# A 64-step recurrence taken four times at a time, with the first overflow layer in three passes, and the star pass's band of allowed keys added by VectorE

## The chip, the core and the metric
The kernel runs on one core of a Trainium2 chip, as one program. The metric is the time of one execution in device microseconds; lower is better. The five compute queues of the core matter here: TensorE (PE, with its weight loads PEld), VectorE (DVE), ScalarE (ACT), GpSimd (POOL) and SyncE (SP), which issues most of the DMAs. They run side by side and wait for one another through semaphores.

## What is computed
The input x has 64 sequences of 64 times and 256 features. Two residual layers follow one another:

```python
x = x + _L0_ffn_ref(_L0_cond_ref(x, cond, ...), ...)   # star attention, then masked attention
x = x + _L1_ffn_ref(_L1_cond_ref(x, cond, ...), ...)   # recurrence, then experts
# star attention: each time attends to its neighbours and to one key made of cond
K = jnp.concatenate([akb, k_shift], axis=3)            # k_shift: keys of t-1, t, t+1
alphas = jax.nn.softmax(jnp.einsum('blhd,blhjd->blhj', q, K) / sqrt(64), axis=-1)
# recurrence, over 64 times
next_h = jnp.tanh(prev_h @ Wh + xw)
# experts: the first 320 tokens of each expert, and a dense MLP for those that overflow
out = y_tok + (relu(xf @ ow1 + ob1) @ ow2 + ob2) * (1.0 - vmask)
```

Keys outside the band (times t−1, t, t+1, and the key of cond) have no weight: the kernel computes all 64x65 scores of a head and puts −1e30 on those that are not allowed. The dense MLP for overflowing tokens (256 to 1024 to 256) is computed for every token, since only at the end of the recurrence is it known which ones overflow.

## The kernel before
The program is a row of blocks; at the end of each, all engines meet.

**Star pass** (`star_pass`, 43 to 621 us). 16 groups of four sequences; in a group u = 0, 1 is a pair of sequences, `half` = 0, 1 eight of the 16 heads. `scores(g, u)` on TensorE writes for each half two band matmuls (identity times band in bf16, L470) into the PSUM tile `score`, which set it, and 16 calls of 64x64 blocks of q and k (L477), which add to it. `top(g, u, half)` on VectorE takes the row maximum from `score` (L645) and writes `score` minus maximum to `prob` in SBUF (L651); ScalarE takes exp (L758), VectorE sums (L657, L659), GpSimd normalises (`pkey`, L836), TensorE transposes, ScalarE copies that to `probT` (L764), and TensorE's `attend` uses it. The order on TensorE is written out in `step(g)`: scores of (g, 1), values, weights, the projections of group g+1 with `attend` between, the output projection, scores of (g+1, 0), then `masked_qk`, which waits for `yT_lo`. On VectorE `y_low(g, half)` stands behind `top(g+1, 0, half)`. A group takes 34.9 us (from 331.97 to 366.88 by the starts of `acondT`, L672).

**Recurrence** (`recurrence`, 901.5 to 1188.25 us). A pair is two times. `inputs` (L1470) puts x·Wx of a pair into the PSUM tile `ph` in fp32, `step` (L1482) adds h·Wh for one time, ScalarE's tanh (L1572) makes the next h. Since a step waits for the tanh of the step before, TensorE's other work is laid between steps: `mlp_up` (first overflow layer, L1495, in fp32), `rows_and_logits` (L1504, L1506) and `mlp_down` (second layer, L1514 to L1516: three passes of fp32r with high and low parts). An fp32 matmul call is two instructions, an fp32r one a single. VectorE adds the bias and takes relu (`hidden`, L1600), ScalarE copies its high part (`split`, L1566), VectorE the rest (`low`, L1613); `out` (L1619) adds the residual and fills the one tile `y`, which SP stores (L1445); `out` of a pair waits for the store of the one before. 26 of the 32 pairs (`MAIN`) have their overflow layers here, the last six in the next block. At the start SP loads `ow2`, the residual rows (4 MB) and the weights of two experts (L1435 to L1644); GpSimd adds the bias to the rows (L1457).

**Experts** (`experts`, from 1188.25 us). The six late pairs run beside 32 scatters that GpSimd issues (L1752, 1197 to 1239 us); then eight experts. The second expert's first copy is at 1257 us.

## Time and profile before

| what | before |
|---|---|
| timed runs, median (lowest, highest) | 1420.05 us (1418.36, 1432.81) |
| the profiled execution's own time, its span | 1416.53 us, 1414.7 us |
| busy share PE, PEld, DVE, ACT, POOL | 90%, 83%, 53%, 33%, 22% |
| star pass, group | 16 groups of 34.9 us |
| recurrence | 286.7 us; a pair 9.74 us |
| first `out` of the recurrence, its second | 926.3, 944.8 us |
| DMA from 903 to 945 us | 9.74 MB, 232 GB/s |
| store of `y`: last packet after `out` ended | 2.4 us |

The page divides the span into stretches and gives for each the busy time of every engine. The timeline gives one instruction or a merged run per row: start, duration, engine, line, what it writes and reads; in brackets how long the engine was idle before it and who released it. Matmuls overlap, so what one costs is the distance to the next start. PEclk is the TensorE clock granted, as a share of full speed (1.00 is 2.4 GHz, 0.50 is 1.2 GHz).

### The profile page before, as it was taken

To read this page: it belongs to the slowest core of one execution; us is meant where nothing else is said; L and a number is where in the kernel's file an instruction comes from. 1 tells how busy PE (TensorE), PEld (TensorE's weight loads), DVE (VectorE), ACT (ScalarE), POOL (GpSimd) and SP (SyncE) were. 2 spreads that over 40 slices of the span, in tenths; PEclk is the share of its full clock that TensorE was granted. 3 is DMA by queue.
4 is the path that set the end of the run, shared out by engine and by line. 5 is a ranking of instruction groups with operands and counts; after the bars stand their busy time and mean duration, and the time that the engine had idled before them with its cause. 6 is when DMAs were issued, how large, how long until landed. Compare 5 with 4: busy or idle time off the path is not lost. (4 is left out here: it accounts for less than half of the span.)

```text
span 1414.7 us, 43893 instructions
## 1 busy us (share of the span) xinstructions
PE 1277.8 (90%) x17602; PEld 1179.7 (83%) x17602; DVE 746.8 (53%) x1589; ACT 467.9 (33%) x966; POOL 306.4 (22%) x556
## 2 busy tenths in 40 slices
PE   6699999999999999853999999889999998979886
PEld 4599999999999999743777777789999997978886
DVE  3655555555555555442566666234444443557774
ACT  2233333333333333312344444211221222145452
POOL 0011111111111111111222222060000002745453
PEclk9899999999999999966999999899999999989998
DMA  7111111111111110025654543570000001345430
GB/s 250 41 33 34 32 32 32 32 32 32 32 32 32 32 32 25 27 56 106 155 129 100 130 105 84 111 184 11 15 13 13 15 12 49 119 117 175 151 110 28
DMA packets 95389, 97.24 MB, mean 69 GB/s; under 512 B 21506, under 2 KB 88836, under 8 KB 95136
## 3 DMA queue, kind: packets, MB, share of 16 engines
q1 hardware_dynamic: 90624, 86.79, 23.6%
q0 software_dynamic: 3584, 8.99, 2.0%
q8 instruction: 45, 0.74, 0.2%
q10 hardware_dynamic: 1120, 0.59, 0.2%
q14 instruction: 16, 0.13, 0.0%
HBM read 63.88 MB, written 32.79 MB: 68 GB/s over the span
## 5 line engine op out<-in xcount | busy, mean ns | idle before, releaser
L836 POOL TENSOR_TENSOR pkey<-prob,sm 128x256 f32<-128x256 f32 x128 | 74.6, 614 | 453.2 <-DVE sm L659 453.2
L1495 PE MATMUL pm<-h,ow 128*128 128x128 f32 x832 | 98.6, 277 | 0.0
L1495 PEld LDWEIGHTS pm<-h,ow 128*128 128x128 f32 x832 | 95.0, 192 | 0.0
L1600 DVE TENSOR_SCALAR ohid<-pm,ob 128x128 f32<-128x128 f32 x208 | 58.3, 344 | 41.7 <-PE pm L1495 41.4
L1572 ACT ACTIVATE h<-ph,rb 128x64 f32<-128x64 f32 x128 | 34.5, 314 | 127.4 <-PE ph L1482 127.2
L1353 ACT COPY mprobT<-mps 128x512 f32<-128x512 f32 x64 | 37.5, 585 | 116.4 <-PE mps L1196 116.3
L645 DVE TENSOR_REDUCE mx<-score 128x8 f32<-128x528 f32 x64 | 44.7, 699 | 56.2 <-PE score L477 56.2
L1138 POOL TENSOR_TENSOR rq<-q_pad,rq_one 16x40 f32<-16x40 f32 x128 | 32.0, 250 | 185.6 <-PE mps L1179 158.4
L1482 PE MATMUL ph<-h,wh 128*128 128x64 f32 x512 | 66.5, 274 | 0.4 <-ACT h L1572 0.4
L1514 PE MATMUL py<-w_hi,hid_lo 128*128 128x256 f32 x208 | 61.9, 298 | 4.9 <-DVE hid_lo L1613 4.9
L1482 PEld LDWEIGHTS ph<-h,wh 128*128 128x128 f32 x512 | 64.1, 197 | 0.6 <-ACT h L1572 0.6
L1285 DVE TENSOR_REDUCE mmx<-mps 128x8 f32<-128x512 f32 x64 | 48.1, 752 | 26.4 <-PE mps L1179 25.8
L1979 DVE TENSOR_TENSOR hid_lo<-fv,hid_hi 128x320 fp32r<-128x320 f32 x64 | 56.8, 896 | 6.2 <-ACT hid_hi L1888 3.9
L1515 PE MATMUL py<-w_lo,hid_hi 128*128 128x256 f32 x208 | 59.6, 286 | 0.0
L1516 PE MATMUL py<-w_hi,hid_hi 128*128 128x256 f32 x208 | 59.5, 286 | 0.0
L1842 PE MATMUL pyo<-w_hi,hid_lo 128*128 128x256 f32 (+1 forms) x192 | 57.6, 300 | 0.0
L1566 ACT CAST hid_hi<-ohid 128x1024 fp32r<-128x1024 f32 x26 | 27.2, 1046 | 90.3 <-PE py L1516 88.0
L1843 PE MATMUL pyo<-w_lo,hid_hi 128*128 128x256 f32 (+1 forms) x192 | 56.6, 295 | 0.0
L1844 PE MATMUL pyo<-w_hi,hid_hi 128*128 128x256 f32 (+1 forms) x192 | 56.3, 293 | 0.0
L1321 DVE TENSOR_TENSOR x<-mps,xb 128x256 f32<-128x256 f32 x32 | 13.6, 424 | 79.7 <-PE mps L1253 77.0
L1462 POOL COPY x1T<-h 128x256 f32 x6 | 2.4, 400 | 243.8 <-ACT h L1572 243.8
L1826 PE MATMUL phid<-xeT_hi,ew_lo 128*128 128x320 f32 x128 | 41.2, 322 | 14.9 <-DVE fv L1960 13.2
(326 smaller groups left out, 4157.1 us busy)
## 6 DMA issues: line engine op xcount, KB each, us to landing
fk<-in_L_ffn_w SPq DMA_DIRECT2D x16, 1024.0 KB
v_half<-fv_d SPq DMA_DIRECT2D x32, 272.0 KB, 4.2
fv_d<-x1T SPq DMA_DIRECT2D x16, 272.0 KB
xrow<-in_x SPq DMA_DIRECT2D x16, 256.0 KB, 2.7
fq_d<-x1T SPq DMA_DIRECT2D x32, 128.0 KB
fk_d<-x1T SPq DMA_DIRECT2D x32, 128.0 KB
mxrow<-in_x SPq DMA_DIRECT2D x16, 256.0 KB, 4.4
x_d<-x SPq DMA_DIRECT2D x32, 128.0 KB, 3.2
```

What stands on the lines that cost most here:

```text
L836: m = pool.tensor_tensor(pkey[:, SPB * half:SPB * half + SPB, q], prob[u][:, half, q, :, 1 - q:1 - q + L], bc(sm[u][:, half, q], [P, SPB, ...
L1285: dve.tensor_reduce(mx[:, half], score[:, half], X, ALU.max).then_inc(S["max_done"], 1)
L1482: ins = pe.matmul(ph[u][m][:, par * B:(par + 1) * B], wh[:, k, m * P:(m + 1) * P], src[:, k, o:o + B], start=False, stop=True, skip_group_ ...
L1495: m = pe.matmul(pm[half][:, n * P:(n + 1) * P], ow1[:, k, f * P:(f + 1) * P], h[u][:, k], start=(k == 0), stop=(k == KT - 1))
L1514: pe.matmul(py[:, 0:D], hid_lo[:, f], ow2_hi[:, f], start=(f == 0), stop=False)
L1515: pe.matmul(py[:, 0:D], hid_hi[:, f], ow2_lo[:, f], start=False, stop=False)
L1516: m = pe.matmul(py[:, 0:D], hid_hi[:, f], ow2_hi[:, f], start=False, stop=(f == FT - 1))
L1600: dve.tensor_scalar(hid[:, f], pm[half][:, n * P:(n + 1) * P], ob1[:, f:f + 1], 0.0, ALU.add, ALU.max).then_inc(mlp["hid_done"], 1)
L1842: pe.matmul(out, lo, w2_hi[:, f], start=(f == 0), stop=False)
L1843: pe.matmul(out, hi, w2_lo[:, f], start=False, stop=False)
L1844: m = pe.matmul(out, hi, w2_hi[:, f], start=False, stop=(f == FT - 1))
L1979: dve.tensor_tensor(hT_lo[:, f], hT[:, f], hT_hi[:, f].bitcast(F32), ALU.subtract).then_inc(S["hid_lo"], 1)
```

## The change
Star pass: the band matmuls are gone, `score` is cleared once by VectorE, the score matmuls set it. `top` first adds the band from the constants into `prob`, then takes the maximum from `prob` and subtracts in place. TensorE waits for the add (`copied`) instead of the subtract, and the waits for q and k stand before the transposes.

Recurrence: a quad is four times. h is kept for four times; `inputs` has 256 columns. ScalarE and VectorE split h of a quad into `h_hi` and `h_lo`, GpSimd and VectorE split `ow1` once, and `mlp_up` runs as three fp32r passes over 256 columns, in two halves behind steps 0 and 1. Rows and `mlp_down` stand behind steps 2 and 3; `mlp_down` is for the quad two before. Buffers move: h, `hid` and `ow2` lie in room that expert 1's weights and the rows take later, so SP loads expert 1 in the next block.

```diff
--- before.py
+++ after.py
-            def scores(g, u):
+            def keys_waits(g):
 
                 pe.wait_ge(S["q_done"], g * 4 + 4)
                 pe.wait_ge(S["k_done"], g * 4 + 4)
                 pe.wait_ge(S["ak_set"], g + 1)
-                at_least(pe, S["sub_done"], g * 4 + 2 * u)
+                at_least(pe, S["copied"], g * 4)
+
+            def scores(g, u):
+
                 for half in range(2):
-                    for q in range(2):
-                        pe.matmul(score[:, half, q, 0:SPB * W0], ident_h[:], band_h[:, q].rearrange("p n w -> p (n w)"),
-                                  start=True, stop=True)
                     for n in range(SPB):
...
                                 m = pe.matmul(score[o:o + 64, half, q, n * W0:n * W0 + L + 1],
                                               qT[r, p, u * P + q * L:u * P + (q + 1) * L],
-                                              kT[r, p, u, q * (L + 1):(q + 1) * (L + 1)], start=False, stop=True,
-                                              skip_group_check=True, tile_position=(64 * a, o))
+                                              kT[r, p, u, q * (L + 1):(q + 1) * (L + 1)], start=True, stop=True,
+                                              tile_position=(64 * a, o))
                     m.then_inc(S["s_ps"], 1)
...
             turn_x(1)
+            keys_waits(0)
+            pe.wait_ge(S["score_zero"], 1)
             scores(0, 0)
+            pe.wait_ge(S["copied"], 2)
             pe.wait_ge(S["xT_lo"], 2)
...
                 through_wo(g, 0)
                 turn_cond(g, not more)
+                if more:
+                    keys_waits(g + 1)
                 if ahead(g, 2):
                     turn_x(g + 2)
                 if more:
...
-                for u in range(2):
-                    masked_v(g, u)
+                masked_v(g, 0)
+                if more:
+                    pe.wait_ge(S["copied"], g * 4 + 6)
+                masked_v(g, 1)
...
             def top(g, u, half):
 
                 dve.wait_ge(S["s_ps"], g * 4 + (2 * u + half + 1))
-                dve.tensor_reduce(mx[:, half], slots(half), X, ALU.max).then_inc(S["max_done"], 1)
-                dve.wait_ge(S["max_done"], g * 4 + (2 * u + half + 1))
                 if u == 1:
                     at_least(dve, S["acond_done"], g * 2)
                 else:
                     at_least(dve, S["acond_done"], g * 2 - 1)
-                dve.tensor_tensor(prob[u][:, half], slots(half), bc(mx[:, half], [P, 2, SPB, W0]),
-                                  ALU.subtract).then_inc(S["sub_done"], 1)
+                band = const("band").rearrange("p (q w) -> p q w", q=2).unsqueeze(2).broadcast_to([P, 2, SPB, W0])
+                part = prob[u][:, half]
+                dve.tensor_tensor(part, slots(half), band, ALU.add).then_inc(S["copied"], 1)
+                dve.wait_ge(S["copied"], g * 4 + (2 * u + half + 1))
+                dve.tensor_reduce(mx[:, half], part, X, ALU.max).then_inc(S["max_done"], 1)
+                dve.wait_ge(S["max_done"], g * 4 + (2 * u + half + 1))
+                dve.tensor_tensor(part, part, bc(mx[:, half], [P, 2, SPB, W0]), ALU.subtract).then_inc(S["sub_done"], 1)
...
+            dve.memset(score[:], 0.0).then_inc(S["score_zero"], 1)
             x_low(0)
...
-    ow2 = sbuf(c, "ow2", [P, FT, D])
+    ow2 = cut(h_rows.rearrange("p j d -> p (j d)"), STEPS2 * (D + 1) - FT * D, (FT, D))
-    h = [sbuf(c, f"h{u}", [P, KT, 2 * B]) for u in range(2)]
-    hid = sbuf(c, "ohid", [P, FT, P])
+    h = [cut(ew_room, 4096 + 2048 + u * KT * 4 * B, (KT, 4 * B)) for u in range(2)]
+    h_hi, h_lo = (sbuf(c, n, [P, KT, 4 * B], F32R) for n in ("h_hi", "h_lo"))
+    hid = cut(ew_room, 4096, (FT, 2 * P))
+    hid_hi, hid_lo = (part[:, :, 0:2 * P] for part in hid_parts)
+    ow1_hi, ow1_lo = w1_parts
...
-        for e in range(2):
-            load_expert(nc, sp, t, e, ew1[e], ew2[e], eb1[e], e_loaded[e])
+        load_expert(nc, sp, t, 0, ew1[0], ew2[0], eb1[0], e_loaded[0])
...
+        pool.wait_ge(start_loaded, 96)
+        pool.tensor_copy(ow1_hi[:], ow1[:]).then_inc(S["ow1_hi_done"], 1)
         pool.wait_ge(S["rest_loaded"], 64)
...
-        def inputs(j, u):
+        def inputs(n, u):
             for m in range(KT):
                 for k in range(KT):
-                    pe.matmul(ph[u][m][:, 0:P], wx[:, k, m * P:(m + 1) * P],
-                              x1T[:, k, bass.ds(j * 2, 2)].rearrange("p t b -> p (t b)"),
+                    pe.matmul(ph[u][m][:, 0:4 * B], wx[:, k, m * P:(m + 1) * P],
+                              x1T[:, k, bass.ds(n * 4, 4)].rearrange("p t b -> p (t b)"),
                               start=(k == 0), stop=(k == KT - 1), skip_group_check=True)
...
-        def mlp_up(j, u):
-
-            pe.wait_ge(S["h_done"], j * 4 + 4)
-            pe.wait_ge(mlp["hid_done"], j * 8)
-            for half in range(2):
-                for n in range(4):
+        def mlp_up(n, half):
+
+            pe.wait_ge(S["split_lo"], n + 1)
+            for i in (2 * half, 2 * half + 1):
+                if not isinstance(n, int) or n * 16 + 4 * i > 4:
+                    pe.wait_ge(mlp["hid_done"], n * 16 + (4 * i - 4))
+                for m in range(2):
+                    f = 2 * i + m
+                    out, cols = pm[i % 2][:, m * 2 * P:(m + 1) * 2 * P], slice(f * P, (f + 1) * P)
                     for k in range(KT):
-                        f = 4 * half + n
-                        m = pe.matmul(pm[half][:, n * P:(n + 1) * P], ow1[:, k, f * P:(f + 1) * P], h[u][:, k],
-                                      start=(k == 0), stop=(k == KT - 1))
-                m.then_inc(mlp["hid_ps"], 1)
-
-        def rows_and_logits(j, u):
-            pe.wait_ge(S["h_done"], j * 4 + 4)
-            pe.wait_ge(S["row_done"], j)
-            pe.wait_ge(S["logit_done"], j)
+                        pe.matmul(out, ow1_lo[:, k, cols], h_hi[:, k], start=(k == 0), stop=False)
+                        pe.matmul(out, ow1_hi[:, k, cols], h_lo[:, k], start=False, stop=False)
+                        ins = pe.matmul(out, ow1_hi[:, k, cols], h_hi[:, k], start=False, stop=(k == KT - 1))
+                ins.then_inc(mlp["hid_ps"], 1)
...
+        def quad(n, u, up=True, down=True):
+
+            inputs(n, u)
+            for i in range(4):
+                step(n, u, i)
+                if i < 2 and up:
+                    mlp_up(n - 1, i)
+                if i >= 2:
+                    rows_and_logits(n - 1, 1 - u, i - 2)
+                    if down:
+                        mlp_down(n - 2, i - 2)
...
-        pair(1, 1, True)
+        for i in range(4):
+            step(0, 0, i, i == 0)
+        quad(1, 1, down=False)
...
-                pair(n * 2 + u, u)
+                quad(n * 2 + u, u)
+        quad(QMAIN - 1, 0)
+        quad(QMAIN, 1)
+        quad(QMAIN + 1, 0, up=False)
+        quad(QMAIN + 2, 1, up=False, down=False)
+        for i in range(2):
+            rows_and_logits(QUADS - 1, 1, i)
...
-            act.wait_ge(mlp["hid_done"], j * 8 + 8)
-            act.wait_ge(mlp["y_ps"], j)
-            act.copy(hid_hi, hid[:]).then_inc(mlp["hi_done"], 1)
...
+        def split(n):
+
+            for half in range(2):
+                act.wait_ge(mlp["hid_done"], n * 16 + (8 * half + 8))
+                if not isinstance(n, int) or n > 0:
+                    act.wait_ge(mlp["y_ps"], n * 2)
+                part = slice(4 * half, 4 * half + 4)
+                act.copy(hid_hi[:, part], hid[:, part]).then_inc(mlp["hi_done"], 1)
...
+        def state_high(n, u):
+
+            act.wait_ge(S["h_done"], n * 8 + 8)
+            if not isinstance(n, int) or n > 0:
+                act.wait_ge(mlp["hid_ps"], n * 4)
+            act.copy(h_hi[:], h[u]).then_inc(S["split_hi"], 1)
+
+        def quad(n, u, wide=True, narrow=True):
+
+            if wide:
+                split(n - 2)
+            for i in range(4):
+                tanh(n, u, i)
+            if narrow:
+                state_high(n, u)
...
+        for i in range(4):
+            tanh(0, 0, i)
+            if i == 1:
+                act.wait_ge(S["rest_loaded"], 64)
+                act.copy(ow2_hi[:], ow2).then_inc(S["ow2_hi_done"], 1)
+        state_high(0, 0)
...
+        act.wait_ge(S["kept"], 1)
...
+                dve.wait_ge(mlp["lo_done"], n * 2)
+            for i in range(4):
+                dve.wait_ge(mlp["hid_ps"], n * 4 + (i + 1))
+                for m in range(2):
+                    f = 2 * i + m
+                    dve.tensor_scalar(hid[:, f], pm[i % 2][:, m * 2 * P:(m + 1) * 2 * P], ob1[:, f:f + 1], 0.0,
+                                      ALU.add, ALU.max).then_inc(mlp["hid_done"], 2)
+
+        def state_low(n, u):
+            dve.wait_ge(S["split_hi"], n + 1)
+            dve.tensor_tensor(h_lo[:], h[u], h_hi[:].bitcast(F32), ALU.subtract).then_inc(S["split_lo"], 1)
...
+        def out(n, i):
+            j = n * 2 + i
             dve.wait_ge(mlp["y_ps"], j + 1)
-            dve.wait_ge(mlp["stored"], j * 32)
+            if not isinstance(j, int) or j > 0:
+                dve.wait_ge(mlp["stored"], j * 32)
             dve.wait_ge(S["base_done"], j + 1)
             dve.tensor_tensor(y[:], py[:, 0:D], x1_rows[:, bass.ds(j, 1)].rearrange("p a d -> p (a d)"),
                               ALU.add).then_inc(mlp["y_done"], 1)
...
+        def quad(n, u, up=True, down=True):
+            if down:
+                low(n - 2)
+            if up:
+                hidden(n - 1)
+            for i in range(2):
+                rows(n - 1, i)
+                if down:
+                    out(n - 2, i)
+            if up is not None and (not isinstance(n, int) or n < QMAIN):
+                state_low(n, u)
+
+        dve.wait_ge(S["ow1_hi_done"], 1)
+        dve.tensor_tensor(ow1_lo[:], ow1[:], ow1_hi[:].bitcast(F32), ALU.subtract).then_inc(S["ow1_lo_done"], 1)
         dve.wait_ge(S["rest_loaded"], 64)
...
@@ -1683,6 +1738,7 @@
     def _(sp):
         sp.dma_start(b2.rearrange("p e d -> p (e d)"),
                      t["L1_ffn_b2"].rearrange("e d -> (e d)").partition_broadcast(P)).then_inc(S["b2_loaded"], 16)
+        load_expert(nc, sp, t, 1, ew1[1], ew2[1], eb1[1], e_loaded[1])
```

VectorE in the star pass, in the piece that makes `yT_lo` of a group; before:

```order
L677 TENSOR_TENSOR xT_lo<-bankD,xT_hi 128x512
L645 TENSOR_REDUCE mx<-score 128x8
L651 TENSOR_TENSOR prob<-score,mx 128x528
L682 SCALAR_TENSOR_TENSOR yT_lo<-bankA,bo,yT_hi 128x256
L645 TENSOR_REDUCE mx<-score 128x8
L651 TENSOR_TENSOR prob<-score,mx 128x528
L682 SCALAR_TENSOR_TENSOR yT_lo<-bankB,bo,yT_hi 128x256
```

And now (line numbers are those of the changed kernel):

```order
L684 TENSOR_TENSOR xT_lo<-bankD,xT_hi 128x512
L655 TENSOR_TENSOR prob<-score,consts 128x528
L657 TENSOR_REDUCE mx<-prob 128x8
L659 TENSOR_TENSOR prob<-prob,mx 128x528
L689 SCALAR_TENSOR_TENSOR yT_lo<-bankA,bo,yT_hi 128x256
L655 TENSOR_TENSOR prob<-score,consts 128x528
L657 TENSOR_REDUCE mx<-prob 128x8
L659 TENSOR_TENSOR prob<-prob,mx 128x528
L689 SCALAR_TENSOR_TENSOR yT_lo<-bankB,bo,yT_hi 128x256
```

One instruction more stands ahead of each `yT_lo`, and the maximum no longer reads PSUM.

TensorE in the recurrence, from the inputs to the second step; before:

```order
L1470 MATMUL ph<-x1T,sims 128x128
L1470 ISA
L1470 MATMUL ph<-x1T,sims 128x128 x3
L1479 REGISTER_ALU
L1482 MATMUL ph<-h,wh 128x64 x4
L1489 REGISTER_ALU
L1490 REGISTER_ALU
L1495 MATMUL pm<-h,ow 128x128 x16
L1479 REGISTER_ALU
```

And now, up to the first of the 24 instructions between steps 0 and 1:

```order
L1534 MATMUL py<-w_hi,hid_hi 128x256
L1479 ISA
L1479 MATMUL ph<-x1T,sims 128x256
L1479 ISA
L1479 MATMUL ph<-x1T,sims 128x256 x3
L1488 REGISTER_ALU
L1491 MATMUL ph<-fk,wh 128x64 x4
L1501 ISA
L1506 MATMUL pm<-h_hi,ew_lo 128x256
```

The 16 calls in fp32 (32 instructions) have become 24 instructions with high and low parts and twice the columns, and the same number follows step 1.

VectorE in the recurrence, now, behind the loop, where full quads are written out: one quad, from its `low` (L1651) to its `h_lo` (`fk` is the room of h and hid, `fq` of rows):

```order
L1651 TENSOR_TENSOR hid_lo<-fk,hid_hi 128x4x256 x2
L1630 TENSOR_SCALAR fk<-pm,ob 128x256 x8
L1640 COPY fq<-prow 128x256
L1641 TENSOR_TENSOR logits<-prow,rbias 128x8
L1659 TENSOR_TENSOR oy<-py,fv 128x256
L1640 COPY fq<-prow 128x256
L1641 TENSOR_TENSOR logits<-prow,rbias 128x8
L1659 TENSOR_TENSOR oy<-py,fv 128x256
L1635 TENSOR_TENSOR h_lo<-fk,h_hi 128x512
```

`h_lo` stands behind the second `oy` of the quad, and `hid_lo` of the next quad behind `h_lo`.

## Rows read from the trace of the kernel before

**Rows 1.** Busy time by stretch: stretch, us, busy us (instructions) by engine, PEclk, DMA, GB/s

```profile
43.00:610.00 567.00, 547.35 (x7924) 511.52 (x7927) 298.15 (x525) 199.58 (x410) 98.32 (x256) 0.98 0.10 31
903.00:909.00 6.00, 5.60 (x27) 5.41 (x27) 0.00 (x0) 1.25 (x4) 0.00 (x0) 0.50 0.90 230
944.00:947.00 3.00, 0.53 (x2) 0.56 (x3) 2.09 (x5) 0.00 (x0) 0.00 (x0) 0.50 0.10 23
```

**Rows 2.** Timeline (start, duration, ...) of TensorE: one pair of the recurrence

```profile
999.99 1.05 PE L1470 MATMUL ph<-x1T,sims 128*128 x8
1000.87 1.00 PE L1482 MATMUL ph<-h,wh 128*128 128x64 f32 x8
1001.71 3.79 PE L1495 MATMUL pm<-h,ow 128*128 128x128 f32 x32
1005.34 1.00 PE L1482 MATMUL ph<-h,wh 128*128 128x64 f32 x8
...
1006.77 0.36 PE L1514 MATMUL py<-w_hi,hid_lo 128*128 128x256 f32 x1
...
1009.73 0.49 PE L1470 MATMUL ph<-x1T,sims 128*128 x3
```

**Rows 3.** Timeline of TensorE in one group of the star pass

```profile
339.52 0.36 PE L438 MATMUL bankD<-yT_hi,wy_lo 128*128 128x256 f32 x1 [0.48 <-DVE yT_lo L682]
...
343.88 0.40 PE L470 MATMUL score<-band_h,ident_h 128*128 128x264 bf16 x2
344.21 0.70 PE L477 MATMUL score<-kT,qT 64*64 64x65 f32 x32
344.84 0.40 PE L470 MATMUL score<-band_h,ident_h 128*128 128x264 bf16 x2
...
350.81 0.36 PE L438 MATMUL bankD<-xT_hi,wq_lo 128*128 128x256 f32 x1
```

**Rows 4.** Timeline of ScalarE and VectorE in the same pair as rows 2

```profile
1000.24 1.05 ACT L1566 CAST hid_hi<-ohid 128x1024 fp32r<-128x1024 f32 x1 [3.28 <-PE py L1516]
1001.69 0.54 ACT L1572 ACTIVATE h<-ph,rb 128x64 f32<-128x64 f32 x2 [0.41 <-PE ph L1482]
1001.39 1.22 DVE L1613 TENSOR_TENSOR hid_lo<-ohid,hid_hi 128x1024 fp32r<-128x1024 f32 x1 [0.50 <-ACT hid_hi L1566]
```

**Rows 5.** Timeline of ScalarE, VectorE and TensorE at the recurrence's start

```profile
911.34 1.90 ACT L1577 CAST w_hi<-ow 128x2048 fp32r<-128x2048 f32 x1 [3.03 <-DMA ob<-in_L_ffn_ob]
944.77 0.42 DVE L1619 TENSOR_TENSOR oy<-py,fv 128x256 f32<-128x256 f32 x1 [11.38 <-DMA out<-oy]
946.47 0.55 PE L1514 MATMUL py<-w_hi,hid_lo 128*128 128x256 f32 x1 [3.98 <-DVE hid_lo L1613]
```

**Rows 6.** Timeline: the last step of the recurrence and the next block's first instruction

```profile
1185.06 1.08 PE L1482 MATMUL ph<-h,wh 128*128 128x64 f32 x8
...
1188.25 0.35 SPq L1684 DMA_DIRECT2D fv<-in_L_ffn_b  x1
```

**Rows 7.** Timeline of VectorE in the group of rows 3

```profile
333.75 0.69 DVE L645 TENSOR_REDUCE mx<-score 128x8 f32<-128x528 f32 x1
...
335.87 0.70 DVE L645 TENSOR_REDUCE mx<-score 128x8 f32<-128x528 f32 x1
336.60 0.71 DVE L651 TENSOR_TENSOR prob<-score,mx 128x528 f32<-128x528 f32 x1
338.79 0.48 DVE L682 SCALAR_TENSOR_TENSOR yT_lo<-bankB,bo,yT_hi 128x256 fp32r<-128x256 f32 x1 [1.48 <-ACT yT_hi L776]
...
350.06 0.65 DVE L657 TENSOR_REDUCE sm<-prob 128x8 f32<-128x528 f32 x1
```

**Rows 8.** Timeline of ScalarE in the same group: the two exps

```profile
348.49 1.21 ACT L758 ACTIVATE prob<-prob 128x528 f32<-128x528 f32 x2
```

**Rows 9.** Timeline: GpSimd in the star pass, VectorE beside GpSimd's adds

```profile
350.31 2.33 POOL L836 TENSOR_TENSOR pkey<-prob,sm 128x256 f32<-128x256 f32 x4 [6.99 <-DVE sm L659]
...
918.88 1.80 DVE L1613 TENSOR_TENSOR hid_lo<-ohid,hid_hi 128x1024 fp32r<-128x1024 f32 x1 [0.78 <-ACT hid_hi L1566]
```

184 lines of the change are left out of this document (77 added, 107 removed).

## The prediction

> **What bounds the kernel now.** I read the busy time by stretch first. In the star pass TensorE is busy 547 of 567 us, VectorE 298 [rows 1]. So TensorE's queue is the path there: an instruction taken from it counts in full until something it waits for comes too late, and one given to VectorE is free until TensorE waits for its result. Then the timelines, for what TensorE pays per piece and where it stands.
>
> Recurrence, one pair of times, by distances between starts [rows 2]: input matmuls 0.88 us (999.99 to 1000.87), a step of 8 instructions 0.84, first overflow layer (32 instructions) 3.63, a step 0.84, transposes and logits 0.59 (up to 1006.77), second overflow layer (24 instructions of 256 columns) 2.96. The sum is 9.74 us and no row in it has an idle time: TensorE is the path here too.
>
> Star pass: a group takes TensorE about 34.9 us, with two waits that matter: 0.48 us before the first masked projection, for `yT_lo` of VectorE, and a gap ahead of 350.81, for `probT` of ScalarE [rows 3].
>
> **The change, recurrence.** Per quad (two pairs) the first layer becomes 8 x 2 x 3 = 48 instructions of 128x256 instead of 64 of 128x128. The form is the second layer's, so 24 of them take 2.96 us [rows 2] and a quad 5.92 instead of 7.26: −1.34. Input matmuls halve in number and double in columns: 1.76 either way. Steps, rows, logits and second layer stay. Quad: 1.76 + 4 x 0.84 + 5.92 + 2 x 0.59 + 2 x 2.96 = 18.14 us, against 19.48.
>
> Does TensorE wait anywhere? Count from the start of a quad's inputs. Step 0 ends at 2.6; then the first layer wants `h_lo` of the quad before. VectorE has `out` ahead of it, over 0.90 after the inputs start (1001.39 less 0.50 idle, [rows 2, 4]); the subtract of 512 elements takes under 0.8 (1024 take 1.22): ready by 1.7, slack 0.9. ScalarE's two `split` copies (1.05 each, first at 0.25) are over at 2.3, the tanh of step 0 is due at 2.5 [rows 4]. `low`, twice 1.22, ends near 4.1, when the first result of the first layer comes at 4.2. Each step's tanh (over 1.36 after the step starts, [rows 2, 4]) lies under 3 us of first or second layer. Stores of `y` follow each other by 4.4 us at the closest instead of 9.7. So nothing waits. The cover is thinnest at `h_lo`: late by 1.5 us, 0.6 us per quad would show.
>
> Twelve quads run in full (2 to 13): 12 x 1.34 = −16.1. The two ends, apart:
> - Start. ScalarE waits for `ow2` until 911.34 and copies it for 1.90 us before it takes up tanh again [rows 5]. Before, TensorE ran the first layer of pair 0 meanwhile; now steps 2 and 3 of quad 0 and all of the first layer stand behind that copy, and step 3 starts at about 913.9. The granted clock was 0.50 from 903 to 909, and 0.50 again at 944 to 947, after TensorE had waited 4 us [rows 1, 5]. With TensorE idle from 911 to 914 I take half clock until about 920.7 (step 1.7, inputs 3.5, step 1.7). The rest of quad 1, 2 x 2.96 + 3 x 0.84 + 2 x 0.59, is 9.6: quad 2 starts at 930.3. GpSimd's copy to `ow1_hi` and VectorE's `ow1_lo` lie in the 10 us before the copy of `ow2` ends; it would take double my guess of 3 to 5 us and 2.3 us to show.
> - A stall that goes. `out` of pair 1 waited 11.38 us for the store before it, queued behind the weights of two experts; TensorE waited 3.98 us, then ran most of a second layer at half clock [rows 5]: 6 us in all. Now one expert (2 MB) loads after the recurrence, and the first `out` comes at about 944 instead of 926. I count the stall as gone.
> - Tail. 930.3 + 12 x 18.14 = 1148.0. Quad 14, without first layer, has steps 0 and 1 bare at 1.41 each: 13.3. Quad 15 up to its last step: 6.0. So the last step starts at 1167.3, before at 1185.06; from there to the next block 3.2 us passed [rows 6], now 3.5, since two groups of rows and a wider copy follow. The next block starts at 1170.8 instead of 1188.25: gain 17.4 us.
>
> The moved load of expert 1 costs nothing: SP issues it at the block's start, its first late store comes 20 us later, the scatters on GpSimd's queue end 50 us later, and its reader is the first copy for the second expert, 69 us in. If it held the stores up by 5 us, they would still end under the scatters.
>
> **The change, star pass.** Removed: two band matmuls per half. The scores of a half start 0.33 us after its band and take 0.63 [rows 3]: minus 0.33 per half, 0.65 per pair of halves, twice per group. Added: one VectorE add per half, ahead of the maximum. Steps that depend on one another follow by 0.73 (335.87 to 336.60); for the maximum, now read from SBUF, I take the sum's 0.65, so 0.69; the subtract 0.70 [rows 7]. A half ends 2.12 after its start. The two places:
> - Scores of the next group (u = 0). VectorE starts at 333.75 as before (it has just finished `xT_lo`). First half over at 335.87, `yT_lo` of bank A 0.48, second half over at 338.3, `yT_lo` of bank B from 338.23. It started at 338.79 before, after 1.48 us idle for ScalarE [rows 7]; with TensorE earlier, ScalarE is there at 338.15. TensorE gains 0.56 of 0.65.
> - Scores of the same group (u = 1). VectorE's second subtract ends 0.78 + 4.16 = 4.94 after the scores begin, exp takes another 0.7, and from there TensorE resumes 1.11 later (349.70 to 350.81, [rows 3, 8]): 6.77 against 6.93 (343.88 to 350.81). TensorE gains 0.16; the rest turns into wait.
> Sum: 15 x 0.56 + 16 x 0.16 = 11.0 us. Clearing `score` once lies under the first transposes.
>
> Bounds. If each of the six VectorE steps costs 0.1 more, the star pass loses 5 us (0.6 off both gains); if 0.05 less, it gains 17. In the recurrence 24 instructions may go at 0.12 throughout (−2 us), and the clock at the start is worth −3 to +5.
>
> On contention: a VectorE subtract of 1024 elements took 1.80 instead of 1.22 us while GpSimd was adding [rows 9]. The Trainium skill, SBUF — State Buffer, section "Who interferes with whom", says that a VectorE instruction with two SBUF inputs and a GpSimd instruction that reads SBUF block each other; the new subtract is one. The trace: GpSimd takes up `pkey` at 350.31 [rows 9], after the `sm` that follows the subtracts, which end at 348.3. Within a turn they do not meet, and the sum takes nothing for it.
>
> On precision passes, the rows give 5.92 / 7.26 = 0.82. The Trainium skill, FP8 and Floating Point Precision, section "TensorE Precision Notes", counts fp32 as four passes; three of four would be 0.75, or −1.8 us per quad. The sum goes by the rows.
>
> **The sum.** 1414.7 − 17.4 − 11.0 = 1386.3 us of span. The profiled execution took 1416.5, the median of the timed runs is 1420.05; carried over, 1420.05 − 28.4 = 1391.6.
>
> **The rivals.**
> - VectorE becomes the bound of the star pass: all it adds (0.68 x 4 = 2.7 us per group) lies on TensorE's path against 1.3 removed, +1.4 x 16 = +22; less 17 for the recurrence: 1425, slower. It decides from 1.1 us per group net. Against it: the 1.48 us of idle [rows 7]. Chance 0.05.
> - The removed matmuls count in full: 31 x 0.65 = −20, 1382.6. It asks for VectorE steps shorter from SBUF, and for ScalarE to follow. Chance 0.13.
> - A new wait in the quad: `h_lo` 1.5 us late, say since `out` ahead of it waits for the store of its neighbour. 12 x 0.6 = +7: 1399. Chance 0.1.
> - The blocking does meet the subtracts, 0.6 us for two per group: +19, 1411. Chance 0.04.
> - The store stall stays, or the clock is low for longer: +5 to +6, 1397. Chance 0.08.
> - Three passes run no faster than the old ones (0.15 us an instruction): the quads save nothing, 1408. Chance 0.03.
>
> **How the numbers follow.** The forecast itself, 1385 to 1397, has 0.57. The range 1379 to 1405 adds the full gain of the star pass and one new wait, and leaves out the bound, the blocking, the slow passes and sums of good bounds. A measurement of this kernel can tell about 1% from no change, here 1405.9 us: faster by over 1% 0.87, within 1% 0.09, slower 0.04.
>
> **What would show it.** A distance of 18.1 us between every second `out`; the first `out` near 944 without a wait of TensorE behind it; granted clock 1.0 from about 920; the recurrence about 17 us shorter. In the star pass a group of about 34.2 us instead of 34.9, with TensorE's wait for `yT_lo` near 0.6 and the one for `probT` near 0.75. If the group stays at 34.9 or grows, my VectorE prices are wrong; if the quad is over 18.4, I missed a wait.

## The result, and the profile of the changed kernel

| what | before | changed |
|---|---|---|
| timed runs, median of 20 (lowest, highest) | 1423.88 us (1416.02, 1432.81) | 1412.40 us (1398.27, 1424.80) |
| ratio of the times, 95% interval | | 0.9907 (0.9886 to 0.9929) |
| the profiled execution's own time, its span | 1416.53 us, 1414.7 us | 1414.01 us, 1412.2 us |
| first to last `acondT` of the star pass | 522.6 us | 517.2 us |
| recurrence (first transpose of cond to the next block's first DMA issue) | 286.7 us | 278.8 us |

The change gains 11.5 us by the medians (0.8%), where 28.4 were forecast. The ratios here and below leave out runs over 1.5% above the fastest of their kernel, which are three of the changed kernel's 20; with these three it would be 0.992. In the two profiled executions the difference is only 2.5 us:

| stretch | before | changed | difference | forecast |
|---|---|---|---|---|
| start to the first `acondT` | 87.7 | 90.0 | +2.3 | 0 |
| star pass from there, 15 groups | 522.6 | 517.2 | −5.4 | −11.0 |
| last `acondT` to the recurrence | 291.2 | 297.2 | +6.0 | 0 |
| recurrence | 286.7 | 278.8 | −7.9 | −17.4 |
| experts to the end of the span | 226.4 | 228.9 | +2.5 | 0 |

The busy times of the changed kernel by stretch answer to [rows 1]:

```profile
43.00:610.00 567.00, 526.74 (x7817) 502.57 (x7818) 343.22 (x592) 205.22 (x411) 99.09 (x256) 0.98 0.10 31
...
935.00:940.00 5.00, 0.00 (x0) 0.00 (x0) 5.00 (x1) 0.00 (x0) 5.00 (x8) 0.70 0.82 235
940.00:945.00 5.00, 2.89 (x13) 2.90 (x14) 4.23 (x3) 0.00 (x0) 1.41 (x3) 0.50 0.00 0
```

In the star pass TensorE has lost 20 us of busy time, VectorE has gained 45, and TensorE now idles 40 us instead of 20. The second row is the surprise: from 935 to 940 us, inside the recurrence, TensorE does nothing, and VectorE is busy all five microseconds with a single instruction, while GpSimd runs eight.

The timeline at that place (start, duration, engine, line):

```profile
929.09 12.33 POOL L1468 TENSOR_TENSOR fv<-fv,ob 128x256 f32 x18
...
930.86 0.62 ACT L1594 CAST h_hi<-fk 128x512 fp32r<-128x512 f32 x1
...
931.51 10.45 DVE L1635 TENSOR_TENSOR h_lo<-fk,h_hi 128x512 fp32r<-128x512 f32 x1
...
941.88 1.21 DVE L1651 TENSOR_TENSOR hid_lo<-fk,hid_hi 128x1024 fp32r<-128x1024 f32 x1
...
942.11 0.57 PE L1506 MATMUL pm<-h_hi,ew_lo 128*128 128x256 f32 x1 [8.39 <-DVE h_lo L1635]
```

`h_lo` of quad 1 subtracts 512 elements and takes 10.45 us. GpSimd's run of bias adds (18 in this row) ends at 941.42, `h_lo` half a microsecond later. TensorE waits 8.39 us for it and then runs at half clock (0.50 from 940 to 945): the 24 instructions from 942.11 to 947.33 take 5.22 us instead of 2.88. All 13 `h_lo` of the program, by source line:

```profile
L1635 DVE TENSOR_TENSOR h_lo<-fk,h_hi x13: 681/681/10451, 918.9 to 1139.3; 128x512 fp32r<-128x512 f32 x13
...
  PE pm L1506: 8.4, 1
```

Minimum and median are 0.68 us; one took 10.45, the only one for which TensorE waited. The first `out` comes at 955.9 instead of the 944 forecast.

A quad in steady state and the last steps, in TensorE's timeline, answer to [rows 2, 6]:

```profile
977.71 1.89 PE L1479 MATMUL ph<-x1T,sims 128*128 x8
979.44 1.00 PE L1491 MATMUL ph<-fk,wh 128*128 128x64 f32 x8
983.14 1.00 PE L1491 MATMUL ph<-fk,wh 128*128 128x64 f32 x8
986.84 1.00 PE L1491 MATMUL ph<-fk,wh 128*128 128x64 f32 x8
987.67 0.39 PE L1519 MATMUL prow<-consts,fk 128*128 128x128 f32 x2
...
1177.92 1.08 PE L1491 MATMUL ph<-fk,wh 128*128 128x64 f32 x8
...
1180.26 0.41 PE L1519 MATMUL prow<-consts,fk 128*128 128x128 f32 x2 [0.68 <-DVE logits L1641]
...
1181.69 0.41 PE L1519 MATMUL prow<-consts,fk 128*128 128x128 f32 x2 [0.68 <-DVE logits L1641]
```

Inputs to step 0: 1.73 us. Step to step: 3.70, twice, so 24 instructions of the first layer take 2.87 to 2.89. The inputs of the next quad stand at 995.61: a quad takes 17.90 us. At the end two groups of rows wait 0.68 us each for VectorE.

The star pass, timeline of the same group as [rows 3, 7, 8]:

```profile
333.74 0.70 DVE L655 TENSOR_TENSOR prob<-score,consts 128x528 f32<-128x528 f32 x1
334.47 0.70 DVE L657 TENSOR_REDUCE mx<-prob 128x8 f32<-128x528 f32 x1
335.21 0.71 DVE L659 TENSOR_TENSOR prob<-prob,mx 128x528 f32<-128x528 f32 x1
...
338.32 0.48 DVE L689 SCALAR_TENSOR_TENSOR yT_lo<-bankB,bo,yT_hi 128x256 fp32r<-128x256 f32 x1
...
339.05 0.36 PE L435 MATMUL bankD<-yT_hi,wy_lo 128*128 128x256 f32 x1 [0.76 <-DVE yT_lo L689]
...
343.56 1.16 PE L474 MATMUL score<-kT,qT 64*64 64x65 f32 x64
344.42 0.71 DVE L655 TENSOR_TENSOR prob<-score,consts 128x528 f32<-128x528 f32 x1 [3.87 <-PE score L474]
...
348.00 0.71 DVE L659 TENSOR_TENSOR prob<-prob,mx 128x528 f32<-128x528 f32 x1
...
348.74 0.65 ACT L766 ACTIVATE prob<-prob 128x528 f32<-128x528 f32 x1 [0.71 <-DVE prob L659]
349.29 0.57 ACT L772 COPY probT<-bankA 128x512 f32<-128x512 f32 x1
...
350.49 0.36 PE L435 MATMUL bankD<-xT_hi,wq_lo 128*128 128x256 f32 x1 [0.89 <-ACT probT L772]
```

The maximum takes 0.70 us from SBUF as it did from PSUM, so a VectorE step costs 0.74, not 0.69. TensorE waits 0.76 us for `yT_lo` and 0.89 for `probT`. The second wait has a detour in it: `probT` is not held up by its own data but stands on ScalarE behind an exp that waits 0.71 us for VectorE's third instruction.

### The profile page after: what moved, and what is told of

It is laid out like the page before. It is cut to its first block and busy times, and to the rows that moved or that the text cites. A ratio compares the mean times of both kernels' runs of the same rounds, so it can differ in the third digit from the quotient of the medians.

```text
span 1412.2 us, 42761 instructions
## 1 busy us (share of the span) xinstructions
PE 1245.8 (88%) x17138; PEld 1153.3 (82%) x17138; DVE 793.0 (56%) x1559; ACT 479.8 (34%) x979; POOL 307.2 (22%) x554
## 5 line engine op out<-in xcount | busy, mean ns | idle before, releaser
L1586 ACT ACTIVATE fk<-ph,rb 128x64 f32<-128x64 f32 x128 | 34.5, 315 | 170.1 <-PE ph L1491 170.0
L655 DVE TENSOR_TENSOR prob<-score,consts 128x528 f32<-128x528 f32 x64 | 44.8, 700 | 54.7 <-PE score L474 54.7
L1491 PEld LDWEIGHTS ph<-fk,wh 128*128 128x128 f32 x512 | 65.3, 195 | 7.2 <-ACT fk L1586 6.2
L1491 PE MATMUL ph<-fk,wh 128*128 128x64 f32 x512 | 66.4, 274 | 5.3 <-ACT fk L1586 5.3
L1630 DVE TENSOR_SCALAR fk<-pm,ob 128x256 f32<-128x256 f32 x104 | 45.6, 479 | 43.6 <-PE pm L1508 43.6
L1506 PE MATMUL pm<-h_hi,ew_lo 128*128 128x256 f32 x208 | 61.5, 295 | 8.4 <-DVE h_lo L1635 8.4
L1507 PE MATMUL pm<-h_lo,ew_hi 128*128 128x256 f32 x208 | 59.1, 284 | 0.0
L1508 PE MATMUL pm<-h_hi,ew_hi 128*128 128x256 f32 x208 | 59.1, 284 | 0.0
L766 ACT ACTIVATE prob<-prob 128x528 f32<-128x528 f32 x64 | 41.8, 653 | 40.5 <-DVE prob L659 40.5
```

Of the source, the lines that this page charges most:

```text
L1491: ins = pe.matmul(ph[u][m][:, i * B:(i + 1) * B], wh[:, k, m * P:(m + 1) * P], src[:, k, o:o + B], start=False, stop=True, skip_group_chec ...
L1506: pe.matmul(out, ow1_lo[:, k, cols], h_hi[:, k], start=(k == 0), stop=False)
L1507: pe.matmul(out, ow1_hi[:, k, cols], h_lo[:, k], start=False, stop=False)
L1508: ins = pe.matmul(out, ow1_hi[:, k, cols], h_hi[:, k], start=False, stop=(k == KT - 1))
```

## The experiments

Times are medians; ratios are to the kernel before, measured beside it. "h_lo" is that of quad 1.

| kernel | us | ratio (95%) | star pass | h_lo | recurrence |
|---|---|---|---|---|---|
| star_only | 1420.1 | 0.9988 (0.9971 to 1.0005) | 517.2 | – | 287.7 |
| quads_only | 1417.7 | 0.9946 (0.9915 to 0.9976) | 522.9 | 10.32 | 279.9 |
| paced_adds | 1399.1 | 0.9859 (0.9818 to 0.9900) | 517.2 | 0.69 | 266.0 |
| gap_adds | 1400.1 | 0.9825 (0.9778 to 0.9872) | 517.3 | 0.72 | 270.5 |
| no_adds, one execution | 1403.3 | – | 517.3 | 0.69 | 266.6 |
| late_load | 1411.5 | 0.9936 (0.9903 to 0.9970) | 517.1 | 0.74 | 270.9 |
| late_load_again, one execution | 1420.9 | – | 517.2 | 8.85 | 282.9 |
| no_band | 1394.4 | 0.9778 (0.9731 to 0.9825) | 500.1 | 9.22 | 283.2 |
| exp_behind | 1397.8 | 0.9814 (0.9770 to 0.9858) | 499.5 | 9.57 | 282.7 |
| sub_behind | 1409.7 | 0.9888 (0.9840 to 0.9936) | 513.5 | 10.37 | 278.2 |
| all_three | 1385.6 | 0.9734 (0.9689 to 0.9779) | 496.0 | 0.69 | 271.8 |
| all_four | 1378.7 | 0.9700 (0.9664 to 0.9735) | 495.5 | 0.69 | 264.9 |

### The two halves of the change apart

star_only is the kernel before with the star pass of the change:

```diff
-                dve.tensor_reduce(mx[:, half], slots(half), X, ALU.max).then_inc(S["max_done"], 1)
+                dve.tensor_tensor(part, slots(half), band, ALU.add).then_inc(S["copied"], 1)
+                dve.tensor_reduce(mx[:, half], part, X, ALU.max).then_inc(S["max_done"], 1)
```

> The star pass of the change with the recurrence of the kernel before. Theory (VectorE's third instruction per half takes back most of what the removed band matmuls give): a group takes 34.57 us as in the changed kernel instead of 34.91, the first attend starts 2.3 us later, the star pass from first to last acondT takes 517 us instead of 523, and the whole gains 3 us: the ratio to the kernel before lies at 0.998. Rival (the star change is worth the 11 us forecast, and something outside it hid this): ratio 0.992, a group at 34.2. Second rival (it costs, by a lower clock in the blocks behind it): ratio over 1.002.

quads_only is the other half, the kernel before with the changed recurrence:

```diff
-        def mlp_up(j, u):
+        def mlp_up(n, half):
+            pe.wait_ge(S["split_lo"], n + 1)
...
```

> The recurrence of the change with the star pass of the kernel before. Theory (a quad is as fast as forecast or faster, 17.90 us by the distance of every second out, and the loss is one long h_lo at the start, while GpSimd adds the bias rows): h_lo of the second quad takes several us up to when GpSimd's adds end, first out near 955, the recurrence takes 279 us against 286.7, ratio 0.994. Rival (the loss comes from the star change's new order of work): no long h_lo here, first out near 945, the recurrence 268 us, ratio 0.987.

`acondT` of star_only by its line, and VectorE's timeline of quads_only:

```profile
L678 DVE TENSOR_TENSOR acondT<-bankC,consts x16: 424/425/426, 89.8 to 607.0; 128x256 f32<-128x256 f32 x16
```

```profile
936.83 10.32 DVE L1628 TENSOR_TENSOR h_lo<-fk,h_hi 128x512 fp32r<-128x512 f32 x1
```

The star change alone is worth nothing that can be measured (its interval holds 1), the quads 0.5%, and the long `h_lo` belongs to them. Together they make the 0.9% of the whole within their intervals.

### What holds h_lo up

paced_adds lets GpSimd add the bias to two rows per quad:

```diff
-        for n in range(4):
-            pool.wait_ge(x1_loaded[n], 32)
-            with pool.Fori(n * CHUNK, (n + 1) * CHUNK) as j:
...
+        def add_rows(n):
+            pool.wait_ge(S["h_done"], n * 8 + 4)
+            for i in range(2):
...
```

> The changed kernel, but GpSimd adds the bias to two rows per quad, each pair of rows after the second step of its quad, instead of to all 32 rows in one run. Theory (VectorE's subtract of two operands in SBUF stands still while GpSimd's adds follow each other without a gap): h_lo of the second quad takes 0.7 us instead of 10.45, TensorE's 8.4 us of waiting and the 5 us at half clock behind it go, first out near 944, recurrence 268 us instead of 278.8, 10 to 11 us off the whole. Rival (it is the DMA traffic of the weights that holds VectorE up, 235 GB/s until 940): h_lo stays long until 940, first out near 955, the time stays.

```profile
929.21 0.69 DVE L1641 TENSOR_TENSOR h_lo<-fk,h_hi 128x512 fp32r<-128x512 f32 x1
```

```profile
925.00:930.00 5.00, 5.00 (x43) 4.85 (x42) 2.91 (x9) 2.51 (x6) 0.00 (x0) 1.00 1.16 208
```

0.69 us, and the recurrence is 12.8 us shorter than in the changed kernel (278.8 to 266.0). 10.9 of them come at this place (28.92 to 17.98 us from inputs to inputs), 1.5 from a lower clock near the end that this execution was spared (see below). The transfers run at 208 GB/s (the last number of the row above) while `h_lo` takes its 0.69 us, so it is not the traffic. no_adds says the same with the work left out:

```diff
-                pool.tensor_tensor(row, row, ob2[:], ALU.add).then_inc(S["base_done"], 1)
+                pool.tensor_tensor(spare[:, bass.ds(j, 1)], ob2[:, 0:1], ob2[:, 0:1], ALU.add).then_inc(S["base_done"], 1)
```

> The changed kernel, but in place of each bias add of 256 columns GpSimd adds one column into a spare tile, so that the rows lack their bias (this part of the computation is left out). The DMA traffic is the same. Theory (it is the adds that hold VectorE up): h_lo of the second quad 0.7 us, first out near 943, recurrence 266 to 268 us. Rival (traffic): h_lo near 10 us.

`h_lo` 0.69 us, recurrence 266.6.

gap_adds keeps the adds in one run but lets each wait for the one before:

```diff
                 pool.tensor_tensor(row, row, ob2[:], ALU.add).then_inc(S["base_done"], 1)
+                pool.wait_ge(S["base_done"], j + 1)
```

> The changed kernel; GpSimd waits for its own add of a bias row before it starts the next, so that the adds no longer overlap; they stay in one run. Theory A (VectorE is kept out because the next add has always asked before the one running ends): with a gap between two adds h_lo gets in after one add, takes 0.7 to 1.5 us, TensorE's 8.4 us of waiting goes, and the time is that of the kernel with paced adds, 1399. Theory B (GpSimd wins whenever both ask, gap or not, and VectorE gets in only where GpSimd stops): h_lo lasts until the last add again, later than before since the adds take longer, and the time is 1412 or more.

GpSimd and VectorE in its timeline:

```profile
927.16 0.72 POOL L1468 TENSOR_TENSOR fv<-fv,ob 128x256 f32 x1 [0.41 <-POOL fv L1468]
928.29 0.73 POOL L1468 TENSOR_TENSOR fv<-fv,ob 128x256 f32 x1 [0.41 <-POOL fv L1468]
```

```profile
927.72 0.72 DVE L1636 TENSOR_TENSOR h_lo<-fk,h_hi 128x512 fp32r<-128x512 f32 x1
```

With a gap of 0.41 us between adds VectorE gets in: 0.72 us, in the one execution that was profiled. Theory B is refuted by it. Theory A fits (without the gap the adds start every 0.68 us and take 0.73), but is not the whole answer, as the meetings below show.

late_load moves expert 0's weights behind the eighth store:

```diff
-        load_expert(nc, sp, t, 0, ew1[0], ew2[0], eb1[0], e_loaded[0])
-        with sp.Fori(0, MAIN) as j:
+        with sp.Fori(0, 8) as j:
...
+        load_expert(nc, sp, t, 0, ew1[0], ew2[0], eb1[0], e_loaded[0])
+        with sp.Fori(8, MAIN) as j:
```

> The changed kernel; the weights of expert 0 (2 MB) are loaded behind the eighth store of y instead of at the start of the recurrence. Theory (GpSimd's adds hold VectorE up, the transfers do not): h_lo of the second quad still takes 8 to 11 us while the weights are not in flight, first out near 955, the time is that of the changed kernel within 0.5%. Rival (the traffic of the weights holds VectorE up): h_lo 0.7 us, first out near 945, 10 us faster.

> The kernel of late_load once more, for a second profile: in the first one h_lo of the second quad took 0.74 us, while the median of its runs was that of the changed kernel. Theory (whether VectorE gets in between GpSimd's adds depends on when it asks, run by run): h_lo is either short, with a time near 1400, or lasts until the adds end, with a time of 1410 or more, and DMA traffic at that point decides nothing. Rival (without the weights in flight h_lo is always short): h_lo 0.7 us again and a time near 1402.

The first profile went against the theory: `h_lo` took 0.74 us in an execution of 1403.0 us, though the median of the runs stayed at 1411.5. In the timeline of that profile GpSimd's adds are no longer 0.68 us apart; six take 6.60 us, since VectorE now takes its turn:

```profile
929.18 6.60 POOL L1473 TENSOR_TENSOR fv<-fv,ob 128x256 f32 x6
```

```profile
930.40 0.74 DVE L1640 TENSOR_TENSOR h_lo<-fk,h_hi 128x512 fp32r<-128x512 f32 x1
```

The second profile of the same kernel, 1420.9 us, shows the other outcome, with no transfer in flight (the last two numbers of the busy times by stretch are the DMA share and GB/s):

```profile
936.88 9.59 POOL L1473 TENSOR_TENSOR fv<-fv,ob 128x256 f32 x14
```

```profile
938.17 8.85 DVE L1640 TENSOR_TENSOR h_lo<-fk,h_hi 128x512 fp32r<-128x512 f32 x1
```

```profile
942.00:946.00 4.00, 0.00 (x0) 0.00 (x0) 4.00 (x1) 0.00 (x0) 4.00 (x7) 0.87 0.00 0
```

So the traffic is excluded as a cause, and at this place whether VectorE gets in is decided execution by execution. Of eight profiles with quads and unbroken adds, `h_lo` of quad 1 was long in seven.

Not every subtract beside the unbroken adds is kept out. In the five profiles without quads `hid_lo` (1024 elements, two inputs in SBUF) falls into the run of adds twice each, and so does `h_lo` of quad 0 in two profiles with quads. All twelve got in at once or after one add, at 1.00 to 1.80 us; two of them:

```profile
934.35 1.28 DVE L1613 TENSOR_TENSOR hid_lo<-ohid,hid_hi 128x1024 fp32r<-128x1024 f32 x1 [0.50 <-ACT hid_hi L1566]
```

```profile
924.18 1.26 DVE L1628 TENSOR_TENSOR h_lo<-fk,h_hi 128x512 fp32r<-128x512 f32 x1 [0.85 <-ACT h_hi L1587]
```

(the first from before_again_1, the second from quads_only). In all twelve VectorE had been idle for about 0.50 us or more just before; the seven long `h_lo`, and the short one of late_load, followed the instruction ahead of them without idle time. No run changes this alone, so what lets VectorE in stays open. That the adds are the cause of the long `h_lo` is shown; that any subtract beside them is held up is not.

> The changed kernel once more. Theory: h_lo of the second quad is long again in most profiles (10 us, time 1410 or more), or short, with a time near 1400; the masked pass 293 to 302 us. It shows whether the spread of the changed kernel, 1398 to 1425 us in 20 runs, goes with this one instruction.

It was long once more: 10.40 us, 1411.6 us, masked pass 294.4. That a lucky `h_lo` makes the changed kernel's shortest runs (three of 20 lie under 1401 us) fits, but none of them was profiled.

### The star pass

no_band leaves out the band and with it VectorE's first instruction per half:

```diff
-                dve.tensor_tensor(part, slots(half), band, ALU.add).then_inc(S["copied"], 1)
-                dve.tensor_reduce(mx[:, half], part, X, ALU.max).then_inc(S["max_done"], 1)
+                dve.tensor_reduce(mx[:, half], slots(half), X, ALU.max).then_inc(S["max_done"], 1)
```

> The changed kernel without VectorE's add of the band: maximum and subtract read score, as before the change, and no band is added at all, so keys outside the band keep their weight (this part of the computation is left out). It shows what the removed matmuls are worth when VectorE pays nothing. Theory (two band matmuls per half are worth 0.83 us per pair of halves and all of it is lost only to VectorE's longer chain): a group takes 33.4 us, the star pass gains 17 to 18 us on the changed kernel, ratio to the changed kernel 0.988. Rival (something else of TensorE's order takes the gain, such as its waits moved ahead of the transposes): a group stays over 34.2 us.

```profile
L676 DVE TENSOR_TENSOR acondT<-bankC,consts x16: 423/425/426, 88.6 to 588.7; 128x256 f32<-128x256 f32 x16
```

500.1 us for 15 groups: 22.5 less than before, 17.1 less than changed. That is the price of VectorE's adds: 1.1 us per group, three quarters of what the matmuls were worth (1.5).

exp_behind lets `probT` pass the second exp on ScalarE; sub_behind lets `yT_lo` pass the second subtract on VectorE:

```diff
-                for half in range(2):
-                    exps(g, 1, half)
+                exps(g, 1, 0)
                 weights_out(g, 0)
+                exps(g, 1, 1)
```

> The changed kernel; in the star pass ScalarE copies probT of the first pair of sequences ahead of the exp of the second pair's second half, not behind it. Theory (at the second place TensorE waits 0.89 us per group for probT, which stands on ScalarE behind an exp that waits for VectorE's third instruction): probT is over at 349.1 in place of 350.4 in the group at 332, the wait falls under 0.15, a group takes 33.8 us instead of 34.57, 11 us off the whole, ratio to the changed kernel 0.992. Rival (TensorE is held there by VectorE's qT or by another of its own waits, not by probT): the group stays within 0.1 of 34.57.

```diff
                 for half in range(2):
                     if more:
-                        top(g + 1, 0, half)
+                        top(g + 1, 0, half, half == 0)
                     y_low(g, half)
+                if more:
+                    subtract(g + 1, 0, 1)
```

> The changed kernel; on VectorE yT_lo of the second bank stands ahead of the subtract of the second half, not behind it. Theory (at the first place TensorE waits 0.75 us for yT_lo, which starts at 338.32 though ScalarE's yT_hi is there at 338.0): yT_lo 0.3 us earlier, group 34.27 instead of 34.57, 4 to 5 us off the whole. Rival (the subtract that moves back comes late for exp, and the time comes back at the next wait): the group stays at 34.57 or grows.

ScalarE's timeline in exp_behind, then TensorE's wait for `yT_lo` in exp_behind and in sub_behind:

```profile
339.54 0.68 ACT L766 ACTIVATE prob<-prob 128x528 f32<-128x528 f32 x1
340.09 0.61 ACT L772 COPY probT<-bankA 128x512 f32<-128x512 f32 x1
340.55 0.63 ACT L772 COPY probT<-bankB 128x512 f32<-128x512 f32 x1
341.03 0.70 ACT L766 ACTIVATE prob<-prob 128x528 f32<-128x528 f32 x1
```

```profile
331.25 0.36 PE L435 MATMUL bankD<-yT_hi,wy_lo 128*128 128x256 f32 x1 [0.76 <-DVE yT_lo L689]
```

```profile
337.04 0.36 PE L435 MATMUL bankD<-yT_hi,wy_lo 128*128 128x256 f32 x1 [0.48 <-DVE yT_lo L694]
```

In exp_behind no instruction of ScalarE waits in this piece, and TensorE's 0.89 us are gone: 499.5 us, 17.7 less than changed, more than the 11 expected, and as much as no_band gained without the adds. The place is another, though: the wait of 0.76 us for `yT_lo`, which the adds had lengthened, is still there. In sub_behind TensorE's wait for `yT_lo` is back at 0.48 us, as before the change [rows 3]: 513.5, 3.7 less.

### The edits together

all_three has paced_adds, exp_behind and sub_behind; all_four also moves the copy of `ow2` out of quad 0:

```diff
         for i in range(4):
             tanh(0, 0, i)
-            if i == 1:
-                act.wait_ge(S["rest_loaded"], 64)
-                act.copy(ow2_hi[:], ow2).then_inc(S["ow2_hi_done"], 1)
         state_high(0, 0)
+        act.wait_ge(S["rest_loaded"], 64)
+        act.copy(ow2_hi[:], ow2).then_inc(S["ow2_hi_done"], 1)
```

> The changed kernel with the three edits together: GpSimd's adds paced by the quads, ScalarE's probT ahead of the second exp, VectorE's yT_lo ahead of the second subtract. Theory (three separate waits of TensorE, so their gains add up): a group 33.2 us, the recurrence 266 us, 12.8 + 17.7 + 3.7 = 34 us off the changed kernel's profile, so 1378 us, ratio to the kernel before 0.969. Rival (one wait hides behind another, or a lower granted clock takes part of it): 1385 or more.

> all_three with a fourth edit at the start of the recurrence: ScalarE copies ow2's high part behind the four tanh of quad 0 and behind h_hi, and VectorE takes h_lo of quad 0 ahead of ow2's low part, so that the wait for ow2 no longer stands between two steps. It tests the forecast's term for the start. Theory (TensorE's idle 2.8 us before step 3, and about 2 us from the half clock behind it, come from that copy): first out 4 to 5 us earlier, the time 4 us under all_three. Rival (the clock stays at half there since TensorE is mostly idle in quad 0 anyway): 2 us or less.

```profile
L684 DVE TENSOR_TENSOR acondT<-bankC,consts x16: 423/424/426, 88.5 to 584.0; 128x256 f32<-128x256 f32 x16
```

In the star pass the two gains add up (496.0 and 495.5 us; 17.7 + 3.7 under the changed kernel's 517.2 would be 495.8). all_three as a whole came 8 us above its expectation, as its rival said: its recurrence took 271.8 us, not 266, with a granted clock of 0.83 from 1130 to 1140 us and 0.59 from 1145 to 1157:

```profile
1130.00:1140.00 10.00, 9.38 (x67) 9.24 (x68) 2.27 (x6) 1.78 (x7) 2.03 (x3) 0.83 0.03 7
1145.00:1157.00 12.00, 9.26 (x48) 8.90 (x48) 1.98 (x8) 2.00 (x8) 2.02 (x3) 0.59 0.02 5
```

This low clock comes with the quads. From quad 14 on, where two steps follow each other with no layer between them, the granted clock is 0.50 for 3.7 to 16.5 us in ten of the thirteen profiles with quads and for 0.5 to 1.6 us in the other three (paced_adds, no_adds, all_four). In the five profiles without quads it stays at 1.00 to the end of the recurrence. It explains most of the spread in the last column of the table: with a short `h_lo` the recurrence takes 265 to 267 us where the low clock lasts under 2 us and 270.5 to 271.8 where it lasts 13; with a long `h_lo` 278 to 280 where it lasts 4, and 283 where it lasts 15 to 17. Which execution gets how much stays open.

The fourth edit brings the first `out` 2.0 us nearer to the recurrence's start (41.1 to 39.1 us), so its rival holds; the medians differ by 6.9 us, but the intervals overlap, and of the 6.9 us between the two recurrences (271.8 and 264.9) 4.9 lie in quads 14 and 15, under that low clock, and not at the edit. all_four beats both kernels: 3.0% under before, about 2% under the changed one.

### The stages whose code is unchanged

> The kernel before once more, for a second profile. In its first profile the masked pass, from the last acondT to the first instruction of the recurrence, takes 291.2 us and the blocks behind the recurrence 226.4; in twelve profiles with the quads the masked pass takes 292.9 to 302.2 and the end 226.6 to 229.5, though neither's code differs. Theory (a matter of the execution: TensorE's granted clock falls in one or another place, and the first profile was a good one): the masked pass takes 294 to 300 us in the new profiles of the kernel before too. Rival (the quads' layout or code slows the stages around them): 290 to 293 us again.

> As for before_again_1, a third profile of the kernel before: by the theory a masked pass of 294 to 300 us in at least one of the new profiles, by the rival 290 to 293 in all.

> star_only once more, a second profile of a kernel without quads but with the star change (its first: masked pass 293.0 us, end 226.7). By the theory of before_again_1 anything from 291 to 300; by the rival 290 to 294.

The masked pass took 296.6, 293.5 and 296.8 us, the three executions 1422.3, 1422.2 and 1424.7. The first profile of before, with 291.2, was a good one, and so was its time (1416.5, at the low end of 20 runs). By the means of three profiles of before and two of the changed kernel the balance is +1.4 up to the first `acondT`, −5.3 star pass, +2.0 masked pass, −8.0 recurrence, +2.3 experts: −7.5 us. That the medians differ by 11.5 is no contradiction: the three profiled executions of the kernel before lie on average 3.5 us under the median of its 20 runs, the two of the changed kernel 0.4 us over theirs. The experts took 226.4 to 226.7 us in four of five profiles without quads and 231.4 in the fifth, 226.6 to 229.5 with quads. Whether 2 us of that belong to the quads (or to expert 1's load, which now lies there) stays open.

## Why the prediction missed

It forecast 28.4 us less and a range of 1379 to 1405; measured were 11.5 us less, 1412.4. The direction was right, the size not. By the means of the profiles the balance is −7.5 us instead of −28.4: the recurrence is short of the forecast by 9.4, the star pass by 5.7, and the stages that the sum put at nothing took 5.8. By its steps:

- **"So nothing waits."** This is the step that failed. The count of what `h_lo` waits for took the subtract as 0.68 to 0.8 us in every quad. In quad 1 it took 10.45, since GpSimd adds bias rows without a gap from 919 to 941 us. The prediction knew the mechanism, had a row of it (1.80 instead of 1.22 us, [rows 9]) and gave it a rival of its own, but asked only whether it meets the star pass's subtracts. The same question was not asked of the other new VectorE instruction with two inputs in SBUF. And the row priced it at 0.6 us a time, one add's length: fair for the `hid_lo` that it showed, and no price for `h_lo`, which missed its turn for the rest of the run. The Trainium skill, SBUF — State Buffer, section "Who interferes with whom", says that the shared ports are an exclusive lock, and that issue order decides which of the two blocks. The traces agree that one blocks the other. By the starts in the trace they differ on the order: adds that start after `h_lo` (931.51) are done before it, and 15 adds end between its start and its end. Cost: quad 2, which waits for this `h_lo`, takes 28.92 us from its inputs to the next (930.90 to 959.82) instead of 17.90, 11.0 us (8.39 of waiting, 2.3 of half clock behind it); the recurrence of paced_adds is 12.8 shorter.
- **The quad.** 18.14 forecast, 17.90 measured: the mechanism is right, an instruction of the first layer goes at 0.12 us and the inputs take 1.73. The 12 quads give 2.9 us more than forecast.
- **The start.** Quad 2 was to begin 28.8 us after the recurrence's start (930.3 less 901.5) and began 26.4 after it (930.90 less 904.45): right, slightly on the safe side. The idle before step 3 is there, 2.8 us.
- **The stall that goes.** Right: no `out` waits for a store. The 6 us went, and a stall of 11.0 us took their place.
- **The tail.** 22.8 us from quad 14 to the next block forecast, 26.6 measured. Two terms were too small. Quad 14 takes 15.06 us instead of 13.3, with the clock at half for 3.4 us around 1164 (13.5 where it is not lowered, as in paced_adds). From the last step to the next block it is 5.34 us instead of 3.5, of which each of the last two groups of rows waits 0.68 us for VectorE.
- **Star pass, first place.** Gain 0.56 forecast, 0.47 measured (339.52 to 339.05).
- **Star pass, second place.** 6.77 us from the scores to the resumed projection forecast, 6.93 measured: no gain, where 0.16 was expected. One undersized term is VectorE's six instructions, 4.29 us (344.42 to 348.71) instead of 4.16, since a maximum from SBUF is not shorter: 0.74 instead of 0.69 a step. The other is their start, 0.86 us after the scores instead of 0.78. With 0.10 more ahead of the scores a group comes to 34.55 (331.95 to 366.50) instead of 34.2, and 15 of them gain 5.4 us, not 10.8. (The bound for steps 0.1 us longer was reckoned wrongly too: 0.6 off both gains makes 15 x −0.04 + 16 x −0.44, a loss of 7.6 us, not of 5.)
- **The first group.** Not in the sum, and +2.3 us in the first two profiles (+1.4 by the means). How much of that the adds cost is not shown: from the first scores to the first `acondT` it takes 27.2, 28.7 and 29.9 us in the three profiles of the kernel before, and 29.4 in both of the changed one.
- **The rivals.** VectorE as a bound in the star pass (0.05), at 1.4 us net per group, is refuted: a group became 0.36 us shorter. But the adds cost more than forecast: 1.1 us of the 1.5 won by no_band, where the forecast had 0.6 of 1.3. "A new wait in the quad" (0.10) named the right instruction, `h_lo`, with another releaser and as 0.6 us in each quad; it was one wait, of 8.4 us. "The blocking" (0.04) had the mechanism and the wrong place. Neither of the last two asked what the blocking would do to `h_lo`.

The moved load of expert 1, the cleared `score` and the stores cost nothing that the traces show beyond the open 2 us of the experts.
